# Layer 0 score stacks made by TensorE, ScalarE and adds in place of on-chip transfers, with a new instruction order, in a two-layer cross-attention kernel

### What is the reference?

```python
# x: queries (16, 256, 256); ctx: keys and values (16, 256, 256); 16 heads of 16
v, k = heads(ctx) @ wv, heads(ctx) @ wk ; q = heads(x) @ wq          # layer 0, weights per head
attn = softmax(where(mask == 0, -1e20, q @ k.T) / 16)
x = layernorm(attn @ v @ w_out + b_out + x)
x = layernorm(relu(x @ w_ff1 + b_ff1) @ w_ff2 + b_ff2 + x)
h = layernorm(x);  x = x + mha(h, h, h, tgt_mask)                     # layer 1, self attention
h = layernorm(x);  x = x + mha(h, ctx, ctx)                           # layer 2, cross attention
h = layernorm(x);  return x + relu(h @ ff_w1 + ff_b1) @ ff_w2 + ff_b2
```

### What was edited?

In layer 0 the stacks are no longer filled by transfers. `q_stack`: the folded query weight is held as four matrices `q0_w[:, c]`, one for each pair of slots, whose columns already repeat each feature over three stack rows, so that one product (`qp`) of 128x128 by 512 gives a pair; ScalarE and then VectorE write it into the stack, with a per-row factor `less` between the two passes that leaves the high part on some rows and the rest on others. `k_stack`: the context is read three times from HBM into `k_raw` (which shares memory with `probs`), and for each pair ScalarE makes one pass (`kt`) and VectorE (first pair of lane 0) or GpSimd (the other seven) one add (`ka`). The four fills with constants go; `k_raw` is cleared instead. The context for layer 2 (`ctxT`) is loaded again, later, where the queries were. The first layer 0 score product of a pair waits for that pair alone, and the first exponential for all eight key pairs. The high part of the weight splits moves to ScalarE, in pieces of 512 columns instead of 256. The output product `o` is issued as two steps, one for each half of the features. Identity copies move from VectorE to GpSimd. `COST` is revised, and `BONUS` now gives one searched rank for every operation, so the order of all engines changes throughout.

```diff
 PIECES = {"ff1": FF // PIECE, "qkv": 3 * FT * E // PIECE}
...
-            p.add(G, ("split", n, 0, i), "split", [(G, ("load", n, 0))] + before)
+            p.add(A, ("split", n, 0, i), "split", [(G, ("load", n, 0))])
+            p.add(G, ("split", n, 0, i), "split", [(A, ("split", n, 0, i))] + before)
...
+            if l == 0:
+                for c in range(PAIRS):
+                    step = ("qp", 0, s, c)
+                    p.add(T, step, "qp", ([(G, ("load", "xT1", 0))] if s else []) + ([(T, ("qp", 0, s, c - 1))] if c else []), takes=("one", step))
+                    p.add(A, step, "qp", [(T, step)])
+                    p.add(V, step, "qp", [(A, step)], gives=[("one", step)])
+                    p.add(A, ("kt", 0, s, c), "kt", [(Y, ("rows", 0, s))] + ([(G, ("load", "kraw1", 0))] if s else []))
+                    p.add(ADD_ON[s, c], ("ka", 0, s, c), "ka", [(A, ("kt", 0, s, c))])
...
+                        c = 2 * hs + sp
+                        if l == 0:
+                            ready = [(V, ("qp", 0, s, c)), (ADD_ON[s, c], ("ka", 0, s, c))]
...
+                    if l == 0:
+                        shift = shift + [(ADD_ON[other, c], ("ka", 0, other, c)) for other in range(LANES) for c in range(PAIRS)]
+                    p.add(A, step, "ex", [(T, step)] + ([(A, first)] if kt else []) , gives=[("pair", step)])
...
+            for f in range(FT):
+                stored = [(V, ("nz", l, s, f)), (G, ("load", "wo", 0)) if l else (A, ("fold", 0, 0))]
+                p.add(T, ("o", l, s, f), "o", stored + ([(T, ("o", l, s, 0))] if f else []),
+                      takes=None if f else ("one", ("o", l, s)))
...
+        if "rank" in bonus:
+            rank[x] = bonus["rank"][number[x]]
+            continue
...
+        def pair_of(stack, s, c):
+            return stack[:, s, 2 * c:2 * c + 2].rearrange("p n q -> p (n q)")
+
+        k_raw = probs[:, 1:].rearrange("p b t n s -> p b (t n) s")
...
+                    rows_of = dram["ctxT"][s].rearrange("(i c) t -> i c t", c=PAIRS)[:, first:last]
+                    for r in range(R_ROWS):
+                        dst = k_raw[r::PARTS, s, 2 * first:2 * last].rearrange("p (c n) t -> p c (n t)", n=2)
+                        sp.dma_start(dst, rows_of).then_inc(landed[name], 16)
+
+                sp.dma_start(consts[:], dram["consts"]).then_inc(landed["consts"], 16)
+                sp.wait_ge(raw_cleared, 1)
+                raw_pairs(0, 0, 1, "kraw0_first")
+                sp.wait_ge(raw_cleared, 2)
+                raw_pairs(0, 1, PAIRS, "kraw0")
...
+                pool.wait_ge(landed["consts"], 16)
+                nc.gpsimd.tensor_copy(ident_bf[:], ident)
+                nc.gpsimd.tensor_copy(ident_swap[:, 0:HROWS], ident[:, HROWS:P])
+                nc.gpsimd.tensor_copy(ident_swap[:, HROWS:P], ident[:, 0:HROWS]).then_inc(ident_ready, 1)
...
+                    if kind == "ka":
+                        c = step[3]
+                        pool.wait_ge(k_changed.sem, k_changed.after(step_of("kt", step)))
+                        dst = pair_of(k_stack, s, c)
+                        nc.gpsimd.tensor_tensor(dst, dst.bitcast(F32), pair_of(k_raw, s, c), ALU.add
+                                                ).then_inc(k_added["gpsimd"].sem, 1)
...
-                        if not past("pool", landed[l], 16):
-                            pool.wait_ge(landed[l], 16)
-                        nc.gpsimd.tensor_copy(hi, raw).then_inc(split_hi.sem, 1)
-                        pool.wait_ge(split_hi.sem, split_hi.after(step))
+                        if not past("pool", split_hi.sem, split_hi.after(step)):
+                            pool.wait_ge(split_hi.sem, split_hi.after(step))
                         nc.gpsimd.tensor_tensor(lo, raw, hi.bitcast(F32), ALU.subtract).then_inc(split_lo.sem, 1)
...
+                        if l == "kraw1":
+                            pool.wait_ge(raw_cleared, 3)
+                            for r in range(R_ROWS):
+                                pool.dma_start(k_raw[r::PARTS, 1],
+                                               dram["ctxT"][1].rearrange("(i c) t -> i c t", c=PAIRS)
+                                               ).then_inc(landed[l], 16)
+                        else:
+                            pool.dma_start(*loads[l]).then_inc(landed[l], 16)
...
+                    elif kind == "split":
+                        raw, hi, lo = split_piece(l, step[3])
+                        if not past("act", landed[l], 16):
+                            act.wait_ge(landed[l], 16)
+                        nc.scalar.activation(hi, raw, ACT.Copy).then_inc(split_hi.sem, 1)
...
+                    elif kind == "qp":
+
+                        nc.scalar.activation(pair_of(q_stack, s, step[3]), d.rearrange("p a q -> p (a q)"), ACT.Identity,
+                                             bias=col[:, C_QS:C_QS + 1], scale=less[:, LESS_Q:LESS_Q + 1]).then_inc(ev, 1)
+                    elif kind == "kt":
+
+                        c = step[3]
+                        if not past("act", k_rows_set[s], 16):
+                            act.wait_ge(k_rows_set[s], 16)
+                        raw_landed = landed["kraw1" if s else "kraw0" if c else "kraw0_first"]
+                        if not past("act", raw_landed, 16 * R_ROWS):
+                            act.wait_ge(raw_landed, 16 * R_ROWS)
+                        nc.scalar.activation(pair_of(k_stack, s, c), pair_of(k_raw, s, c), ACT.Identity,
+                                             bias=col[:, C_KS:C_KS + 1], scale=less[:, LESS_K:LESS_K + 1]
+                                             ).then_inc(k_changed.sem, 1)
...
+                        if l == 0:
+                            for made in (("ka", 0, other, c) for other in range(LANES) for c in range(PAIRS)):
+                                added = k_added[ADD_ON[made[2:]]]
+                                if not past("act", added.sem, added.after(made)):
+                                    act.wait_ge(added.sem, added.after(made))
...
-                if not past("dve", landed["cols"], 16):
-                    dve.wait_ge(landed["cols"], 16)
-                nc.vector.tensor_copy(k_stack[:, 0].rearrange("p n s -> p (n s)"),
-                                      col[:, C_KS:C_KS + 1].to_broadcast([P, SLOTS * S])).then_inc(stacks_filled[0], 1)
-
-                if not past("dve", landed["consts"], 16):
-                    dve.wait_ge(landed["consts"], 16)
-                nc.vector.tensor_copy(ident_bf[:], ident)
-                nc.vector.tensor_copy(ident_swap[:, 0:HROWS], ident[:, HROWS:P])
-                nc.vector.tensor_copy(ident_swap[:, HROWS:P], ident[:, 0:HROWS]).then_inc(ident_ready, 1)
+                nc.vector.memset(k_raw[:, 0, 0:2], 0.0).then_inc(raw_cleared, 1)
+                nc.vector.memset(k_raw[:, 0, 2:SLOTS], 0.0).then_inc(raw_cleared, 1)
+                nc.vector.memset(q0_w.rearrange("p c (x r) -> p c x r", r=PARTS)[:, :, :, R_ROWS:PARTS], 0.0)
+                nc.vector.memset(k_raw[:, 1], 0.0).then_inc(raw_cleared, 1)
+
+                dve.wait_ge(landed["consts"], 16)
+                nc.vector.tensor_reduce(less[:], ident.rearrange("p (i r) -> p r i", r=PARTS)[:, 1:R_ROWS], AX.X, ALU.add,
+                                        negate=True).then_inc(less_ready, 1)
                 dve.wait_ge(heads_product, 1)
-                nc.vector.tensor_scalar(q0_w[:], one_ps[:, 1, 0, 0:P], E ** -0.5 / HD ** -0.5, None, ALU.mult
-                                        ).then_inc(q0_ready, 1)
+                q0_from = one_ps[:, 1, 0, 0:P].rearrange("p (x c) -> p c x", c=PAIRS).unsqueeze(3)
+                nc.vector.tensor_scalar(q0_w.rearrange("p c (x r) -> p c x r", r=PARTS)[:, :, :, 0:R_ROWS],
+                                        q0_from.to_broadcast([P, PAIRS, P // PARTS, R_ROWS]),
+                                        E ** -0.5 / HD ** -0.5, None, ALU.mult).then_inc(q0_ready, 1)
...
+                    elif kind == "qp":
+
+                        dve.wait_ge(ev, evac_count(step, 1))
+                        dst = pair_of(q_stack, s, step[3])
+                        nc.vector.tensor_tensor(dst, d.rearrange("p a q -> p (a q)"), dst.bitcast(F32), ALU.add
+                                                ).then_inc(ev, 1)
+                    elif kind == "ka":
+                        c = step[3]
+                        dve.wait_ge(k_changed.sem, k_changed.after(step_of("kt", step)))
+                        dst = pair_of(k_stack, s, c)
+                        nc.vector.tensor_tensor(dst, dst.bitcast(F32), pair_of(k_raw, s, c), ALU.add
+                                                ).then_inc(k_added["vector"].sem, 1)
...
                         else:
-                            ctx_ready()
+                            ctx_ready(s)
```

More of the change, by code:

```diff
@@ L103 @@
[L103 to L114, removed]
@@ new lines @@
+WIRE_FREE_AT = 7.0
```

(63 more changed lines are left out.)

215 lines of the change are left out of this document (95 added, 120 removed), and 7 rows, old and new, of tables (COST, LOAD_KB).

### What did one profiled run look like?

How to read it: one execution, slowest core, us unless ns; L and a number is a source line. 1 busy time by engine, 2 the same in 40 slices (tenths; PEclk the granted TensorE clock), 3 DMA queues, 4 the chain that set the end, 5 groups by cost and what they waited for, 6 DMA issues and landing times. The chain is left out here.

```text
span 228.4 us, 3950 instructions; the slowest of 8 cores (221.6 to 228.4 us)
## 1 busy us (share of the span) xinstructions
PE 201.0 (88%) x1585; PEld 138.1 (60%) x1585; DVE 143.1 (63%) x266; ACT 87.0 (38%) x135; POOL 76.6 (34%) x131
## 2 busy tenths in 40 slices
PE   8638889669899999879999889988898999999994
PEld 3314355346498997737756567566544555698993
DVE  2851998912954075966959964586996985834101
ACT  4702047346434221130372454711126756433120
POOL 7300145692936269230015737924000103021000
PEclk9988999958999999999999999999799999999999
DMA  5594257910500400070352240423230310000011
GB/s 119 173 376 182 90 150 164 229 35 3 190 8 0 141 0 0 0 276 3 141 164 117 80 175 16 142 84 118 77 138 4 128 62 6 1 0 3 1 45 46
DMA packets 8945, 21.05 MB, mean 92 GB/s; under 512 B 1212, under 2 KB 1612, under 8 KB 8672
## 3 DMA queue, kind: packets, MB, share of 16 engines
q0 software_dynamic: 2128, 9.12, 13.1%
q1 hardware_dynamic: 5648, 9.84, 12.1%
q10 hardware_dynamic: 1152, 1.85, 2.4%
HBM read 10.45 MB, written 0.52 MB: 48 GB/s over the span
## 5 line engine op out<-in xcount | busy, mean ns | idle before, releaser
L1023 DVE TENSOR_REDUCE m_tok<-pair_ps 128x4 f32<-128x1024 f32 x48 | 55.9, 1215 | 13.2 <-PE pair_ps L1325 13.0
L917 ACT ACTIVATE probs<-pair_ps 128x1024 f32<-128x1024 f32 x48 | 46.6, 1018 | 33.4 <-PE pair_ps L1325 33.4
L1078 DVE TENSOR_TENSOR y<-one_ps,res 128x512 f32<-128x512 f32 x10 | 6.9, 691 | 40.2 <-PE one_ps L1292 21.2
L1292 PE MATMUL one_ps<-ff_w,hid 128*128 128x256 f32 x128 | 29.4, 379 | 0.0
L1135 PE MATMUL one_ps<-hT,ff_w 128*128 128x256 f32 x192 | 26.3, 290 | 1.1 <-DVE hT L1003 1.1
L1325 PE MATMUL pair_ps<-q_stack,k_stack 64*128 64x256 f32 x192 | 23.5, 343 | 4.2 <-DMA q_stack<-nmT 3.9
L1135 PEld LDWEIGHTS one_ps<-hT,ff_w 128*128 128x128 f32 x192 | 24.1, 188 | 3.0 <-issue 1.3
L1343 PE MATMUL one_ps<-probs,v_ones 128*32 128x256 f32 x384 | 25.3, 385 | 0.0
L1292 PEld LDWEIGHTS one_ps<-ff_w,hid 128*128 128x128 f32 x128 | 23.5, 190 | 2.7
L901 ACT ACTIVATE hid<-one_ps,col 128x256 f32<-128x256 f32 x32 | 13.4, 470 | 29.1 <-PE one_ps L1135 29.1
L1325 PE MATMUL pair_ps<-k_stack,q_stack 64*128 64x256 f32 x192 | 24.0, 340 | 0.3 <-DMA q_stack<-qT 0.2
(11 more groups left out here) (111 smaller groups left out, 271.6 us busy)
## 6 DMA issues: line engine op xcount, KB each, us to landing
q_stack<-qT SPq DMA_DIRECT2D x15, 256.0 KB, 2.5
ff_w<-in_ff POOLq DMA_DIRECT2D x4, 512.0 KB, 4.6
ff_w<-in_ff POOLq DMA_DIRECT2D x2, 1024.0 KB, 6.0
k_stack<-ctxT ACTq DMA_DIRECT2D x6, 256.0 KB, 4.2
ff_w<-in_qkv POOLq DMA_DIRECT2D x2, 768.0 KB, 4.7
k_stack<-kT SPq DMA_DIRECT2D x6, 256.0 KB, 2.4
k_stack<-ctxT SPq DMA_DIRECT2D x6, 256.0 KB, 2.5
row<-in_rows POOLq DMA_DIRECT2D x2, 512.0 KB, 7.6
```

Source lines behind the costliest of these rows:

```text
L917: nc.scalar.activation(probs[:, UNIT["probs", key], kt].rearrange("p n s -> p (n s)"), pair_ps[:, UNIT["pair", step]].rearrange("p h k s - ...
L1023: nc.vector.tensor_reduce(found, pair_ps[:, UNIT["pair", step]], AX.X, ALU.max).then_inc(taken(step).sem, 1)
L1292: mm = nc.tensor.matmul(d[:, t], hid[:, k, P * t:P * t + P], ff2_w[:, l, k], start=(k == t == 0), stop=(k == NF - 1), skip_group_check=True)
```

### How long did it take before?

| what | before |
|---|---|
| time, median of 3 runs | 231.89 us (231.68 to 232.37) |
| the profiled execution's own time | 230.25 us |
| its span, slowest core | 228.4 us (cores: 221.6 to 228.4) |
| mean granted TensorE clock, dies | 0.973 and 0.977 |
| PE busy | 201.0 us (88%) |
| DVE busy | 143.1 us (63%) |
| ACT busy | 87.0 us (38%) |
| POOL busy | 76.6 us (34%) |
| HBM read | 10.45 MB |

### What was expected?

Where the change acts, the making of the layer 0 stacks and then VectorE were taken as the bound. 231.9 - 10.8 (earlier start) + 5 (VectorE's extra work) - 1 (later stages) = 225.1 us; predicted 225.0 us, range 218.5 to 230.5 us.

### Faster or slower?

Faster: a run takes 2.6% less time than it did.

The changed kernel takes 226.0 us (median of 4 runs, 225.44 to 226.29) beside 231.78 us for the kernel before: a ratio of 0.9742 with a 95% interval of 0.9709 to 0.9776, so it is faster by 2.6%. The profiled execution took 226.29 us, with a span of 224.1 us on its slowest core. The profiled executions before and after differ by 4.0 us (230.25 and 226.29 us), the medians by 5.8 us.

A forecast was written before the change was run, and what follows sets the result against it.

The forecast's parts named there:

- The first score starts at about 10.5 us: Layer 0 start: without the stack transfers the first score product starts at about 10.5 us, not 21.27 us, giving 10.8 us.
- VectorE's extra work takes back 5 us: Layer 0: more half-stack adds on VectorE, less the dropped work, cost some 5 us net of the earlier start.
- no sooner than 35 us: Layer 0: with 31 us of VectorE work from about 4 us, what stood at 40 us is reached no sooner than 35 us.
- early gain of 5 to 6 us: Start of the kernel: what remains of the 10.8 us from the earlier first score after VectorE's extra work, 5 to 6 us.
- The two-step product and the lighter GpSimd add about 1 us: Later, PE-bound stages: the output product by feature group and lighter GpSimd splitting gain about 1 us.
- The way to the other side: Layer 0 held back by all that was won, weight loads and splits late: about 234 us; chance of slower 0.10.

### Why the number was right and the reasoning was not

The prediction of 225.0 us came within 1.0 us of the measured 226.0 us, but its sum had the gain in the wrong place. It forecast 5 to 6 us from the start of the kernel and 1 us from the rest; the start lost 2.5 us and the rest won 6.7 us. Two misses of opposite sign nearly cancelled, and that was luck.

**The cause of the outcome.** The gain is the new order of layers 1 and 2 together with the output product in two steps. From the end of feed-forward stage 0 to the end of the kernel the time fell from 133.2 to 126.5 us on the slowest cores, while everything ahead of it grew from 92.0 to 94.5 us. With the late order of the kernel before put back and all else kept, the changed kernel took 230.51 us (ratio 0.998). The kernel before with only the late order took 227.9 us (0.984), and with the late order and the two-step product, without any layer 0 work, 225.54 us against 230.95 us (0.977), as fast as the changed kernel. Each of the two parts is worth less alone than beside the other: over the late part of the span the order alone took off 2.1 us on the kernel before, the two-step product in the old order at most 1.2 us (measured with the rest of the change in place), and both together 5.5 us on the kernel before. The 1.2 us that the changed kernel has beyond these 5.5 us wasn't taken apart. What the two parts buy is a TensorE that waits less and warms less: between the end of feed-forward stage 0 and that of layer 2 its idle time fell from 9.5 to 7.3 us and the warming products from 14.8 to 10.8 us, while the mean granted clock rose from 0.98 to 1.00 of 2.4 GHz. Less waiting is the larger part: in the kernel before with both parts, 3.7 of the 5.5 us were idle time of TensorE, and up to the end of layer 2 it made 49 warming products, as many as the kernel before. What their smaller number adds in the changed kernel wasn't tried.

**"The first score starts at about 10.5 us."** It started at 15.09 us. The estimate added up the chain of the first pair, and that chain was ready for its add at about 10.7 us; VectorE then still had 3.7 us of mask preparation ahead of the add in its list. Two of those operations were long besides: a cast took 1.40 us that had taken 0.43 us, and a two-column subtraction 1.16 us in place of 0.16 us, both under GpSimd's key adds.

**"VectorE's extra work takes back 5 us."** The total looks right, 31.58 us of VectorE work in the first 40 us where 31 us had been forecast, but it matches by coincidence. By 40 us VectorE had made 12 maxima where it had made 14 before (2.4 us less), and 4.1 us of its work was stretching that nobody had forecast: the two operations above and the two steps of the first negated row maximum (1.28 us in place of 0.16 us, 1.18 us in place of 0.17 us), all beside GpSimd's key adds. The use made of the total was the step that failed. A bound ("no sooner than 35 us") was taken for the time itself, and at 40 us VectorE was behind where it had been and not 5 us ahead. It wasn't busy throughout either (16.74 us of the 20 us up to 40 us). The exponentials could not begin before the last of eight key adds; on the slowest core GpSimd made it at 31.19 us, behind two weight loads and a bias sum that its list had ahead of it, so the first exponential came at 32.57 us, against 32.39 us before. In the median over the cores the first exponential came 2.1 us sooner than before, but the first lane's layer 0 ended 2.9 us later (54.8 us against 51.9 us); there the loss lies behind the first exponential. The forecast of an early gain of 5 to 6 us was a loss of 2.5 us on the slowest cores and 3.6 us in the median.

**"The two-step product and the lighter GpSimd add about 1 us."** This term was mis-sized, by a factor of more than six: the late part of the span gave 6.7 us. Taking the two-step product out of the changed kernel cost 2.4 to 4.6 us of the whole time. The weight split on two engines gave none of it: with the whole split on GpSimd again the kernel took 222.67 us (0.969). The term rested on no row of layers 1 and 2, and the new order of that part, which is half of the span, was given no share of it.

**The way to the other side.** The prediction named that ScalarE's passes, GpSimd's adds and the wait for all key stacks could hold layer 0 back by all that was won. Layer 0 did end later than before, and the trace of the slowest core shows the wait for the last key add. How much each of the three cost was not tried, and a delay that the prediction did not name, the next paragraph's, stands in layer 0 of every core. The time is not slower only because of the late part.

**A cost that nothing had foreseen.** In the changed kernel GpSimd's part of the splits is nothing but subtractions of two SBUF inputs, one behind the other. Beside two residual sums and two such subtractions (46.8 to 50.7 us) a VectorE write of 128x16 elements took 4.23 us in place of 0.17 us, and TensorE waited 3.6 us for it; the write took 4.22 to 4.23 us on every core. With GpSimd made to wait for this write, the next such VectorE operation took 4.12 us in place of 0.42 us and the time stayed at 226.19 us. With the whole split on GpSimd the write took 2.34 us and the part up to the end of feed-forward stage 0 was 3.4 us shorter, but other things moved there too, so what the hold costs the kernel isn't shown. The Trainium skill, page "SBUF — State Buffer", section "SBUF: two separate sides", calls the ports that the two engines share an exclusive lock, taken for a whole instruction by a VectorE operation with two SBUF inputs or by a GpSimd operation, whichever starts first. The trace agrees that the VectorE operation is held and not slowed by a share, with 4.23 us for 0.17 us. It differs in two points: the hold lasted over four GpSimd operations, and the write is recorded as starting at 46.50 us, ahead of the first sum at 46.84 us (starts on GpSimd are rough in the profile).

### What carries over to other kernels?

When a diff also changes the order of everything, cut both spans at the same few milestones before crediting its headline: here the stretch with the rebuilt stacks lost 2.5 us and the stretches behind it won 6.7 us. A chain's ready time isn't a start time; read what stands ahead of its last operation in the list of the engine that runs it, and what the next stage still waits for. Splitting a product at the point where half of its input is ready pays more if the order has something to put between the halves, so measure the two together: with nothing between them it was worth at most 1.2 us over the late part, and on top of the new order, which puts other products between the halves of three of the four, 3.3 us.

### What did the runs show of the hardware?

- VectorE operations with two SBUF inputs were stretched to the end of the GpSimd work beside them: from 0.17 to 4.23 us, from 0.42 to 4.12 us, from 0.16 to 1.16 us. Two with one SBUF input were too: a cast went from 0.43 to 1.40 us, and the high part of a negated 128x16 maximum from 0.16 to 1.28 us. The maxima, which read PSUM, stayed at about 1.21 us. In the longest case the hold lasted over four GpSimd operations in a row, not one. It ended after 2.34 us, with the cast, where a cast with one input followed two sums.
- Moving such a hold doesn't remove it: with GpSimd made to wait for the write, the next two-input operation took 4.12 us and the time stayed at 226.19 us.
- More work on GpSimd made the kernel no slower. With the casts of the weight splits back on it (0.6 us each, between the two-input subtractions) GpSimd's busy time up to the end of feed-forward stage 0 was 63.3 us in place of 55.0 us, and that end came 3.4 us sooner. Of these, 1.9 us are the shorter hold of one VectorE write.
